# Mixing stage of a two-layer network: a new order of the software pipeline, and the bias and shares on other engines

### Which function is being tuned?

```python
x = x + attention(layernorm(x))
h = layernorm(x)
sel = argmax(chooser(h[:, -1, :]))                  # one expert per sequence
x = x + h + 0.3 * ((gelu(h @ W1[sel] + b1[sel]) @ W2[sel] + b2[sel]) @ Wo + bo)
y = layernorm(x)
prev = scan(state = y + state * d)                  # over the tokens of a sequence
v, r = mix_v(y, prev) @ Wv, sigmoid(mix_r(y, prev) @ Wr)
x = x + r * (v @ Wo)
z = layernorm(x)
top2 = top_k(softmax(router_ln(z) @ router_w + router_b), 2), weights renormalized
x = x + sum over top2 of weight * expert(z)
```

### What does the change do?

The values product and its tanh move from the next step into the step of their scan, and the rank product is put in the middle of the values product. On VectorE the scan goes ahead of the search for the best two, and the places move to the next step. All transposes go first in TensorE's step; the third one takes the bank of the second product. The feed-forward bias, which GpSimd added to X, becomes a one-row product accumulated by TensorE. The two shares go from VectorE to ScalarE, and adding the normed input goes one step later. Three experts are folded per step, and ZX gets a fourth buffer, which shares its memory with a set-up array.

```diff
-    FOLD = 2
+    FOLD = 3
-    ZBUFS = 3
+    ZBUFS = 4
...
-        W2t = sb("W2t", [P, E * FT * C])
+        ZX = sb("ZX", [P, ZBUFS, TOP, TPG, ROW])
+        W2t = ZX[:, :, :, :, :].rearrange("p z k t c -> p (z k t c)")[:, 0:E * FT * C]
...
# SyncE
-                    sp.dma_start(BT[:, g % 2, b, :], b2o_rows[bass.ds(e, 1), :].to_broadcast([P, C]))\
+                    sp.dma_start(BR[:, g % 2, b, :], b2o_rows[bass.ds(e, 1), :])\
...
# GpSimd
-            for k in range(STEPS):
-                if valid(k - 1):
-                    add_bias(k - 1)
-                if valid(k - 6):
-                    scatter(k - 6, range(TPG))
+            for g in range(GROUPS):
+                scatter(g)
...
# ScalarE
             def gate(g):
-                act.wait_ge(vg_full, 2 * (g + 1))
                 if g > 0:
                     act.wait_ge(gated, 2 * g)
                 for half in range(2):
+                    act.wait_ge(vg_full, 2 * g + half + 1)
...
-            def lean_to(g):
+            def shares(g):
                 act.wait_ge(found, (g + 1) * N_BEST)
                 if g > 0:
-                    act.wait_ge(goals_in, g * 3)
+                    act.wait_ge(shared, TOP * g)
                 nc.scalar.activation(lean[:, :], behind[:, :], ACT.Tanh, scale=0.5).then_inc(leaned, 1)
+                act.wait_ge(leaned, g + 1)
+                for n, part in enumerate((-0.5, 0.5)):
+                    nc.scalar.activation(ZX[:, g % ZBUFS, n, :, C + 1], lean[:, :], ACT.Identity, bias=half_[:, 0:1], scale=part)\
+                        .then_inc(shared, 1)
...
             for k in range(STEPS):
-                if valid(k - 4):
-                    gate(k - 4)
                 if valid(k - 1):
                     turned(k - 1, ht_full, PT0, HT, ht_out, o_full, 1)
+                if valid(k - 5):
+                    turned(k - 5, zt_full, PO, ZT, zt_out, lg_full, 1)
+                if valid(k - 6):
+                    shares(k - 6)
                 if valid(k - 3):
                     turned(k - 3, yt_full, PT1, YT, yt_out, vg_full, 2)
                 if valid(k - 1):
                     gelus(k - 1)
+                    add_normed(k - 1)
                 if valid(k - 5):
-                    turned(k - 5, zt_full, PT0, ZT, zt_out, lg_full, 1)
+                    copy(k - 5)
...
-                if valid(k):
-                    add_normed(k)
-                if valid(k - 4):
-                    copy(k - 4)
-                if valid(k - 5):
-                    lean_to(k - 5)
+                if valid(k - 3):
+                    gate(k - 3)
...
# VectorE
             for k in range(STEPS):
                 if valid(k):
                     norm_stats(0, k)
-                if valid(k - 6):
-                    shares(k - 6)
                 if valid(k - 2):
                     ffn_residual(k - 2)
+                if valid(k - 6):
+                    places(k - 6)
+                if valid(k - 2):
                     norm_stats(1, k - 2)
                 if valid(k - 4):
                     rwkv_residual(k - 4)
                     norm_stats(2, k - 4)
                 if norms(k):
                     rsqrts(k)
-                if valid(k - 5):
-                    best_two(k - 5)
                 if valid(k - 3):
                     scan(k - 3)
                 if valid(k - 5):
-                    places(k - 5)
+                    best_two(k - 5)
...
# TensorE, second_product
-                        mm = nc.tensor.matmul(PO[:, tile_cols(n)], G[:, b, f, i * P:(i + 1) * P],
-                                              W0[:, g % 2, b, F + f * C:F + (f + 1) * C], start=(f == 0), stop=(f == FT - 1))
+                        nc.tensor.matmul(PO[:, tile_cols(n)], G[:, b, f, i * P:(i + 1) * P],
+                                              W0[:, g % 2, b, F + f * C:F + (f + 1) * C], start=(f == 0), stop=False)
+                    mm = nc.tensor.matmul(PO[:, tile_cols(n)], ones[0:1, :], BR[0:1, g % 2, b, :], start=False, stop=True)
...
# TensorE, values_gates
                     if n % 2 == 1:
                         mm.then_inc(vg_full, 1)
+                    if n == 1 and valid(g - 2):
+                        ranks(g - 2)
...
             for k in range(STEPS):
-                if valid(k - 4):
-                    values_gates(k - 4)
                 # turns of HN (k - 1) and YN (k - 3) as before
...
+                if valid(k - 5):
+                    pe.wait_ge(zn, TPG * (k - 4))
+                    pe.wait_ge(x_ffn, min(k - 1, GROUPS))
+                    turn(ZX[:, (k - 5) % ZBUFS, 0, :, 0:C], zt_full, k - 5, PO)
                 if valid(k - 1):
                     first_product(k - 1)
                 if valid(k - 5):
-                    turn(ZX[:, (k - 5) % ZBUFS, 0, :, 0:C], zt_full, k - 5, PT0)
                     router(k - 5)
                 if valid(k - 1):
                     second_product(k - 1)
-                if valid(k - 5):
+                if valid(k - 3):
+                    values_gates(k - 3)
+                elif valid(k - 5):
                     ranks(k - 5)
```

More of the change, by code:

```diff
@@ L776, in mixers @@
         trib, onesb = sb("trib", [P, P], BF16), sb("onesb", [P, P], BF16)
-        empty = sb("empty", [P, SUB, ROW])
+        empty, half_ = sb("empty", [P, SUB, ROW]), sb("half", [P, 1])
         b2o_rows = chip.dram("b2o_rows", [E, C], F32)
-        W0, BT = sb("W0", [P, 2, BPG, L0.shape[2]]), sb("BT", [P, 2, BPG, C])
+        W0, BR = sb("W0", [P, 2, BPG, L0.shape[2]]), sb("BR", [1, 2, BPG, C])
         stat = sb("stat", [P, 3, TPG, 6])
@@ L790, in mixers @@
         TH, MM = sb("TH", [P, TPG, C]), sb("MM", [P, TPG, C])
-        ZX = sb("ZX", [P, ZBUFS, TOP, TPG, ROW])
         L1, L2 = sb("L1", [P, TPG, ER]), sb("L2", [P, TPG, ER])
@@ L822, in mixers @@
         chain, scales = sem("chain"), sem("scales")
-        hn, xh, biased, ht_full, ht_out, h1_full, g_out, o_full, x_ffn = (
-            sem(n) for n in "hn xh biased ht_full ht_out h1_full g_out o_full x_ffn".split())
+        hn, xh, ht_full, ht_out, h1_full, g_out, o_full, x_ffn = (
+            sem(n) for n in "hn xh ht_full ht_out h1_full g_out o_full x_ffn".split())
         yn, yt_full, yt_out, scanned, vg_full, th_out, gated, x_rwkv = (
             sem(n) for n in "yn yt_full yt_out scanned vg_full th_out gated x_rwkv".split())
-        zn, z_copied, zt_full, zt_out, lg_full, found, masked, ranks_full, run_in, placed, goals_in, leaned = (
-            sem(n) for n in "zn z_copied zt_full zt_out lg_full found masked ranks_full run_in placed goals_in leaned".split())
+        zn, z_copied, zt_full, zt_out, lg_full, found, masked, ranks_full, run_in, placed, goals_in, leaned, shared = (
+            sem(n) for n in "zn z_copied zt_full zt_out lg_full found masked ranks_full run_in placed goals_in leaned shared".split())
         scattered = [sem(f"scattered{n}") for n in range(ZBUFS)]
@@ L883, in experts @@
                     sp.wait_ge(o_full, g - 1)
-                    sp.wait_ge(biased, g - 1)
                 for b in range(BPG):
@@ L916, in _ @@
             nc.gpsimd.memset(ST[:, :, 0:1], 0.0).then_inc(consts, 1)
-            pool.wait_ge(consts, 9)
+            nc.gpsimd.memset(half_[:, :], 0.5).then_inc(consts, 1)
+            pool.wait_ge(consts, 10)
             nc.gpsimd.affine_select(out=tri[:, :], in_=tri[:, :], compare_op=ALU.is_gt, fill=0.0, base=0,
@@ L924, in _, with scatter @@
             nc.gpsimd.memset(empty[:, :, C:ROW].bitcast(I32), 4 * TOKENS).then_inc(pad_set, 1)
[L926 to L940, removed]
+            def scatter(g):
+                pool.wait_ge(placed, (g + 1) * N_PLACE)
+                pool.wait_ge(goals_in, g + 1)
+                pool.wait_ge(shared, TOP * (g + 1))
+                pool.wait_ge(z_copied, g + 1)
+                for i in range(TPG):
                     for n in range(TOP):
@@ L1002, in apply, with add_normed @@
                                          scale=rs[:, k % 2, n, i:i + 1]).then_inc(done, 1)
-            def add_normed(k):
-                act.wait_ge(hn, TPG * (k + 1))
+            def add_normed(g):
+                act.wait_ge(hn, TPG * (g + 1))
                 for i in range(TPG):
-                    x = X[:, k * TPG + i, :]
-                    nc.scalar.activation(x, x, ACT.Identity, bias=nb[:, k % 2, 0, i:i + 1],
-                                         scale=r1[:, k % 2, i:i + 1]).then_inc(xh, 1)
+                    x = X[:, g * TPG + i, :]
+                    nc.scalar.activation(x, x, ACT.Identity, bias=nb[:, g % 2, 0, i:i + 1],
+                                         scale=r1[:, g % 2, i:i + 1]).then_inc(xh, 1)
             def copy(g):
@@ L1015, in copy @@
                 nc.scalar.copy(ZX[:, g % ZBUFS, 1, :, 0:C], ZX[:, g % ZBUFS, 0, :, 0:C]).then_inc(z_copied, 1)
-            def lean_to(g):
+            def shares(g):
                 act.wait_ge(found, (g + 1) * N_BEST)
                 if g > 0:
```

(35 more changed lines are left out.)

### What did one profiled run look like?

The page is one execution under the profiler, slowest core; times in us unless marked ns, Lnnn a source line. Parts: engine busy times, 40 slices in busy tenths (PEclk is TensorE's granted clock), DMA queues, the critical chain, the costliest instruction groups (busy, mean ns, idle before and its releaser), DMA issues. The chain is left out here.

```text
span 1173.4 us, 24458 instructions
## 1 busy us (share of the span) xinstructions
PE 912.6 (78%) x7775; PEld 648.9 (55%) x7775; DVE 726.6 (62%) x2108; ACT 645.7 (55%) x1397; POOL 543.8 (46%) x839
## 2 busy tenths in 40 slices
PE   2289999999999999358877677754159999999950
PEld 0124454444545444257666565543049999999950
DVE  4088999888999895135578888875313333333326
ACT  1038888888888888235476767642024444444420
POOL 7766566566556400001036555555515555555540
PEclk9979999999999999867798999986569999999985
DMA  6322222222222210271012222111144444444439
GB/s 172 93 56 58 58 58 59 79 76 73 58 58 58 67 48 3 56 219 65 31 61 71 80 80 75 60 37 37 50 133 157 156 164 161 158 159 156 157 105 368
DMA packets 95034, 113.56 MB, mean 97 GB/s; under 512 B 13956, under 2 KB 72410, under 8 KB 94848
## 3 DMA queue, kind: packets, MB, share of 16 engines
q1 hardware_dynamic: 86272, 95.08, 26.7%
q0 software_dynamic: 8640, 16.93, 4.4%
HBM read 31.73 MB, written 23.09 MB: 47 GB/s over the span
## 5 line engine op out<-in xcount | busy, mean ns | idle before, releaser
L524 DVE TENSOR_REDUCE attn_NM<-attn_smax 128x2 f32<-128x512 f32 x512 | 325.1, 683 | 58.8 <-PE attn_smax L613 56.6
L461 ACT ACTIVATE attn_PR<-attn_score 128x512 f32<-128x512 f32 x512 | 278.1, 599 | 59.6 <-PE attn_score L629 57.1
L1633 ACT ACTIVATE moe_HG<-moe_xph,moe_We 128x256 f32<-128x256 f32 x284 | 121.4, 473 | 179.2 <-PE moe_xph L1655 179.2
L1581 POOL DMA_INDIRECT results<-moe_YS,moe_IT x142 | 139.5, 983 | 151.3 <-DVE moe_IT L1599 127.2
L629 PE MATMUL attn_score<-attn_QP,attn_KP 64*128 64x256 bf16 x1024 | 165.3, 273 | 12.0 <-DVE attn_NM L524 9.1
L613 PE MATMUL attn_smax<-attn_KP,attn_QP 64*128 64x256 bf16 x1024 | 170.2, 279 | 3.4 <-DVE attn_NM L524 3.3
L942 POOL DMA_INDIRECT sorted_rows<-mix_ZX,mix_SI x128 | 126.6, 989 | 67.5 <-issue 67.5
L1665 PEld LDWEIGHTS moe_xpy<-attn_W2T,moe_HG 128*128 128x128 f32 x1136 | 137.8, 192 | 3.6
L661 PE MATMUL attn_pv<-attn_PR,attn_V 128*32 128x256 f32 x2048 | 136.8, 385 | 3.3 <-ACT attn_PVS L469 2.6
L1665 PE MATMUL moe_xpy<-attn_W2T,moe_HG 128*128 x1136 | 138.1, 275 | 0.0
L1606 DVE TENSOR_TENSOR moe_YB<-moe_xpy,moe_We 128x256 f32<-128x256 f32 x71 | 30.1, 424 | 172.6 <-PE moe_xpy L1665 172.6
(11 more groups left out here) (255 smaller groups left out, 1459.6 us busy)
## 6 DMA issues: line engine op xcount, KB each, us to landing
moe_We<-attn_WX SPq DMA_DIRECT2D x71, 322.0 KB, 2.6
attn_QP<-attn_S SPq DMA_DIRECT2D x96, 128.0 KB
attn_KP<-attn_S SPq DMA_DIRECT2D x96, 128.0 KB
moe_GX<-sorted_rows SPq DMA_DIRECT2D x71, 130.0 KB, 2.1
mix_W<-attn_L SPq DMA_DIRECT2D x32, 257.0 KB, 2.4
moe_Y<-results SPq DMA_DIRECT2D x16, 512.0 KB, 8.0
attn_w_raw<-in_L_ffn_w SPq DMA_DIRECT2D x16, 256.0 KB, 6.6
out<-X SPq DMA_DIRECT2D x8, 512.0 KB, 8.2
```

The source lines that it names most:

```text
L461: nc.scalar.activation(PR[:, n % PRB, :], SC[n % SCB][:, :], ACT.Exp).then_inc(exp_out, 1)
L524: nc.vector.tensor_reduce(NM[:, k % NMB, :, h ^ 1], PM[n % SCB][:, :].rearrange("p (t m) -> p t m", t=TPB), AX.X, ALU.max, negate=True).th ...
L1581: nc.gpsimd.indirect_dma_start(out=results, out_offset=bass.IndirectOffsetOnAxis(ap=IT[:, j % OUTS, n:n + 1], axis=0), in_=YS[:, j % OUTS, ...
L1633: nc.scalar.activation(HG[:, j % 2, n, :], PH[n][:, :], ACT.Gelu, bias=We[:, j % TURN, H + n:H + n + 1])\
```

### How fast was the old version?

| | before |
|---|---|
| median of three runs | 1179.33 us (1176.21 to 1179.85) |
| profiled execution | 1175.48 us, span 1173.4 us |
| TensorE busy | 912.6 us (78%) |
| VectorE busy | 726.6 us (62%) |
| ScalarE busy | 645.7 us (55%) |
| GpSimd busy | 543.8 us (46%) |
| mean granted TensorE clock | 0.908 |
| last indirect scatter of the mixing stage starts | at 845.17 us |
| first transpose of the routed experts | at 861.61 us |

### Did it help?

The kernel now needs 2.9% less time.

The changed kernel takes 1142.33 us (median of four runs, 1137.00 to 1154.05) against 1178.09 us before in the same comparison: a ratio of 0.971, 95% interval 0.9631 to 0.9789. The profiled execution took 1140.23 us, its span is 1138.5 us against 1173.4 us, 34.9 us less.

A forecast was written before the change was run, and what follows sets the result against it. VectorE was to set the full step: 13.2 - 0.8 us busy plus 1.2 us gaps, 13.6 us, taken as 14.0. Full steps 17 us and drain 9 us sum to 26 us, 24 kept: 1155 us, between 1143 and 1167.

The forecast's parts named there:

- the drain: Drain loop: the search for the best two (about 2.9 us) leaves it, so three steps save some 9 us.
- the ten full steps: Mixing stage: a step falls from 15.73 to 14.0 us, so about ten save 1.7 us each, 17 us.
- its wait on the tanh: VectorE's gating: the idle 5.30 us seen in the drain should close, as values product and tanh run behind VectorE's other work.
- The step that failed: VectorE, full steps: the change takes off the two share operations (0.80 us) and the 0.40 us wait ahead of them.
- the bias only as a little work for TensorE: TensorE: the bias product adds a little work, for which it has room; no size given.
- the danger on the other side: TensorE waits for the masks, its clock falls: steps about 16.5 us, kernel 1187 us; slower given 0.04.
- The folds: Early steps: folding three experts a step only moves work between them, counted as zero.

### Why was the prediction right in its direction and too small in its size?

The forecast was 1155 us, 24 us less; the kernel takes 1142.33 us, 35.8 us less, 0.7 us under the forecast range. Where and which way the gain comes was right. Two reasons behind it were wrong, and one term was missing. In size, the terms added up to 26 us, of which 24 were kept, against 34.9 us between the traces: the ramp, in which the pipeline fills, was short by 6.0 us, the drain, in which it empties, by 1.9 us and the ten full steps between them by 1.0 us.

**Full steps: the size was right, the reason half wrong.** The forecast took 14.0 us a step and 17 us in ten steps; measured are 13.90 us and 18.0 us. It held that VectorE would set the pace once its wait on the tanh closed, and that holds: with the two share operations put back on VectorE alone, its work in ten steps grew by 1.8 us and the steps by 1.7 us.

**The step that failed: that taking the shares off VectorE saves 1.2 us a step.** Their row read 0.80 us busy and 0.40 us of wait, and the forecast took both for the price of the shares. Put back alone, they cost 0.17 us a step. The pair takes 0.25 us when no addition runs on GpSimd; the other 0.55 us was VectorE held by GpSimd's bias addition, and the 0.40 us was the tanh of the shares standing late in ScalarE's order. The hold goes with the addition and not with the shares: with the addition alone put back on GpSimd, at another place of its program than before, it held other operations of VectorE, one of them for 1.80 instead of 0.19 us, steps went from 13.90 to 15.44 us and the kernel took 1159.6 us. VectorE's work did fall by about what the forecast took off, from 13.34 to 12.48 us a step, but that rests on the bias leaving GpSimd in the same change; here the number came out by luck. The forecast counted the bias only as a little work for TensorE, which was also off: it is four products of 0.42 us, 1.7 us a step, which TensorE had to spare.

**What the forecast left out: TensorE's clock before the change.** It used the clock only as the danger on the other side. In the ten steps before, the granted clock was 0.93, and 5.6 us of VectorE's time went into waiting for a tanh behind a slowed values product; filling TensorE's waits there with idle transposes brought the clock to 1.00 and gave 5.2 us in ten steps. The danger that the forecast named, a falling clock that makes the loop through TensorE and ScalarE the longer one, is real, but for the old order: with only the order of the values path put back, nine of ten values products started at half clock, steps took 16.90 us and the kernel 1188.0 us. That it comes of TensorE waiting for the masks is shown for the old order with a bias product over 128 rows, where these and the waits for the scan come to 34.0 us in ten steps. With the one-row product they come to 11.4 us, and in six of the ten steps the clock fell while TensorE was busy; why is open.

**The drain was right, a little small.** Forecast were 9 us, measured 10.9 us: the loop fell from 16.66 to 13.54 us, since scan and values product no longer stand behind the search for the best two. With only the old order put back, the drain takes 107.5 us again, against 96.0 us changed and 106.9 us before.

**The folds were not zero.** This is the largest miss: the ramp is 6.0 us shorter, where folding three experts a step was counted as nothing. It stays short (68.4 us) with the old order put back, so that order has no part in it; with the bias back on GpSimd it is 70.7 us, so about 2.3 of the 6.0 us go with the bias. Its fourth step, which no longer folds, fell from 20.96 to 11.60 us, and its first, with three folds instead of two, rose from 13.80 to 17.53 us. The granted clock in the ramp rose from 0.76 to 0.86. Which of the parts that were left in did the rest was not separated by a run.

**The main cause.** Of the 34.9 us between the traces, 18.0 are in the ten full steps and 10.9 in the drain. In the full steps VectorE sets the pace after the change, and it got there by two parts that pay in full only together: the bias addition left GpSimd, where it held VectorE (alone put back: 15.44 us a step), and in the new order nine of the ten values products start at full clock and run beside VectorE's other work (old order alone put back: 16.90 us). With both put back a step takes 17.38 us, against 13.90 us changed. That is also more than the 15.69 us before the change (156.92 / 10), so these figures price the two parts inside the changed kernel and are not shares of the gain. That the order's worth in the full steps is nearly all clock is shown by the old order with a bias product over 128 rows: without filler its clock is 0.80 and a step takes 17.02 us; with TensorE's waits filled the clock is 1.00, a step takes 14.20 us and the kernel 1147.7 us, only 5 us above the changed kernel. The gain itself shows in VectorE's own account of the ten steps before and after: 5.6 us less wait on the tanh, 3.8 us less wait on the shares' input, and 8.0 us of share operations, of which 8.0 - 2.4 = 5.6 us were the hold by the addition, make 17.4 of the 18.0 us.

### What carries over to other kernels?

In these traces a small VectorE operation that took several times its usual time (0.80 instead of 0.25 us, 1.80 instead of 0.19 us) was held by GpSimd, and the profile counts that as busy time and not as a wait: look for what GpSimd does in the same microsecond before you price a row as work, and price its removal where the held engine sets the pace. And before an order of work is called a shorter loop, read the granted clock in the stage: in the old order with the bias over 128 rows, filling TensorE's waits with useless transposes was worth 28 us in ten steps, so there a pause of TensorE ahead of a long product cost 2.8 us a step by the clock that fell.

### What did the runs show of the hardware that was not expected?

A bias product of one row took TensorE longer than one over 128 rows. In the changed kernel it took 646.07 - 645.65 = 0.42 us at full clock, by TensorE's timeline:

```profile
645.65 0.48 PE L1387 MATMUL mix_bpo<-mix_BR,mix_ones 1*128 1x128 f32 x2
646.07 0.71 PE L1385 MATMUL mix_bpo<-mix_W,mix_G 128*128 128x128 f32 x4
```

With 128 rows and as many instructions, in the old order, it took 706.67 - 706.45 = 0.22 us, also at full clock, by the same view:

```profile
706.45 0.39 PE L1388 MATMUL mix_bpo<-mix_BR,mix_part 128*128 128x128 f32 x2
706.67 0.61 PE L1386 MATMUL mix_bpo<-mix_W,mix_G 128*128 128x128 f32 x4
```

The clock can fall while TensorE counts as busy. In the old order with one-row products and filled waits, TensorE was busy 144.80 of 146.79 us in ten steps, and the clock still fell between these two rows of its timeline, the same products taking 1.09 instead of 0.71 us:

```profile
695.16 0.71 PE L1389 MATMUL mix_bpo<-mix_W,mix_G 128*128 128x128 f32 x4
...
696.21 1.09 PE L1389 MATMUL mix_bpo<-mix_W,mix_G 128*128 128x128 f32 x4
```

With 128 rows and filled waits, TensorE was less busy, 131.14 of 141.97 us, and the clock was 1.00 in all ten steps. The Trainium skill says in "TensorE: Matmul & The Clock Gate", Part 1, that the clock is gated by how busy the engine has lately been; the filled kernels agree where waits were taken away (0.80 to 1.00), while in the one-row case the clock fell although the profile counts the engine as busy; why is not shown. The slowest of the changed kernel's four runs, 1154.05 us, has the lowest mean clock, 0.911 against 0.923 to 0.931 in the others; whether the spread of 1137 to 1154 us comes from such falls was not tried.
